# Decoder layer: the experts' first layer computed transposed from fetched weights, norm shifts formed on GpSimd, token numbers on ScalarE

## The chip, the cores and the metric

One core of one Trainium2 chip runs the whole kernel as one program. The metric is the device time of an execution in microseconds (us). TensorE, VectorE, ScalarE, GpSimd and SyncE are called PE, DVE, ACT, POOL and SP in the profile's rows.

## The reference

Input x is 32 sequences of 128 tokens with 128 channels, and a context of the same shape. Three layers follow one another, each added to its input and normalized over the channels:

```
x = layernorm(x + mixer(x))                    # state-space mixer, its convolution's result replaced by ones
x = layernorm(x + attention(x, ctx))           # 8 heads of 16, softmax over the heads
x = layernorm(x + experts(x))
# experts: idx = argmax(softmax(router(x))); only the chosen expert's result is used:
#   h = gelu(x @ w1[idx] + b1[idx])            # 128 -> 512, exact gelu
#   out = (h @ w2[idx] + b2[idx]) * score      # 512 -> 128
```

There are 4096 tokens and 8 experts. All data are float32.

## The kernel before

**Attention stage.** The tokens go through the mixer and the attention in 8 units of four sequences (512 tokens). Five engines run one program each, written out unit by unit (`unit(a)`), and every dependence is a semaphore; the order within `unit` is the order of the work. Unit `a` holds parts of several tokens' units at once: the scores and the softmax of unit a, the second norm of unit a-1, the routing of unit a-2, the mixer's gate and the first norm of units a+1 and a+2. On VectorE each of four sequences j goes through `maximum`, `shift` and `inverse` (the softmax over heads), with `ln2`, `ln1` and `places` between. GpSimd multiplies the exponentials with the inverses (`normalize`, L1075), scales and gates the mixer's output, and raises the variances to the power -1/2 (`ln1_power` L1107, `ln2_power` L1114).

A norm is made in this way: VectorE takes statistics (`layer_norm`, `variance`, L814 to L818), GpSimd makes the reciprocal deviation rs, VectorE makes the shift nb from the mean and rs (`ln1_shift` L884, `ln2_shift` L908), and ScalarE applies both (`normed_x1` L595, `normed_x2` L647). VectorE's `places` forms each token's place in its expert's list (L943 to L945), its score, its number (L951, an addition to the number that lay there two units before) and the list index (L952). GpSimd scatters the tokens by an indirect DMA (L1121) to `expert_lists` in DRAM, a row of 130 numbers for each: the channels, the score, the token's number.

**Between the stages** the lists' lengths become a table of 39 tiles of 128 rows: of tile t the start in `expert_lists` (`tab` row 0) and the expert (row 1).

**Expert stage.** The 39 tiles are taken in groups of three (`GT`); all engines run `group(n, k, par)` in the same software pipeline (`schedule2`: the first five groups and the last four are written out, three rounds of two groups are a loop). SyncE loads the rows of tile t six tiles ahead (`xr`, six slots), when the residual sum of tile t-6 is done. In step t TensorE does this:

```
L513  bias of the first layer into PSUM       # ones3 x bias, bf16 parts
L515  rows of tile t x w1s[expert]            # 128 rows x 512, two passes, w1s and w2s lie in SBUF
L496  transposes the rows of tile t+1
L528  transposes hg (gelu output) of t-1, four blocks
L537, L540  bias and second layer of t-2, four products
```

ScalarE makes the gelu (L708) and copies the transposed rows (L696) and, for the group two before, the normalized output (L717). VectorE copies the transposed hidden layer back (L1027), takes the token number (L1034), forms the residual sum (L1035) and the statistics (L1038), and once a group, in the step s = 1, the variance and a copy of three token numbers to `tix` (L1046). GpSimd makes the power (L1146) and scatters three tiles by `tix` to the output (L1157).

Of the kernel before, what the change touches and what calls it, by code (L numbers as in the profile page):

```python
# [41 lines left out]
CAP = TOK + P  # L42
# [37 lines left out]
def decoder_program(nc, x_t, x_tok, ctx_t, wz_t, wx_t, wdt_t, small, a_log, wout_t, wqkvo_t,  # L80
                    wred_t, wg, w1, w2, b12, consts, out):
    ctx = ExitStack()
    with ctx:
# [3 lines left out]
        def sem(name):  # L87
# [3 lines left out]
        bias_parts = nc.dram_tensor("bias_parts", [3, NE * (FF + P)], BF16, kind="Internal").ap()  # L91
# [10 lines left out]
        w1s = sb("w1s", [P, NE * FF]); w2s = sb("w2s", [P, NE * FC * P])  # L102
        CW = 2 * P + HV + 32 + 4 + 39 * 8 + 4
# [6 lines left out]
        ids = cst[:, o:o + UB]; o += UB  # L110
        tnum = cst[0:1, o:o + NT * NE]; o += NT * NE
# [36 lines left out]
        BW = NE * (FF + P) // P  # L148
        bf = sb("bf", [P, 3, BW]); bp = sb("bp", [P, 3, BW], BF16)
        bias = sb("bias", [P, NE * (FF + P)], BF16)  # L150

        NX = 2 * GT
        xr = sb("xr", [P, NX, ROW]); xrT = sb("xrT", [P, GT, P])

        hg = sb("hg", [P, GT, FF]); hT = sb("hT", [P, GT, FF])
# [15 lines left out]
            "dve act pool rowT rowT_copied hidden gelu hidT hidT_copied y_ready res_ready var3 rstd3 "  # L171
            "shift3 out_ready").split()}
# [4 lines left out]
        rows_in = [sem(f"rows_in{k}") for k in range(NX)]  # L177
        final_out = [sem(f"final_out{k}") for k in range(NX)]
# [32 lines left out]
        def _(sp):  # L211
# [22 lines left out]
            sp.dma_start(bf[:, 0, :], b12).then_inc(S["bias_in"], 16)  # L234
            sp.dma_start(w1s[:, :], w1).then_inc(S["experts_in"], 16)
# [24 lines left out]
            def group(n, k, par):  # L260
                if isinstance(n, int) and n >= NG:
                    return
                for s in range(GT):
# [9 lines left out]
                    sp.dma_start(xr[:, slot, :], lists[bass.ds(at, P), :]).then_inc(rows_in[slot], 16)  # L273

# [8 lines left out]
        def _(pe):  # L283
# [203 lines left out]
            XT, Y = ps[:, 0, 0:P], ps[:, 7, 0:P]  # L487
            pe.wait_ge(S["table_ready"], 1)
            pe.wait_ge(S["experts_in"], 32)
# [8 lines left out]
            experts = {}  # L498
            turn_rows(0, 0, 0)

            def group(n, k, par):
                whole = isinstance(n, int)
                if whole and n == NG - 2 or not whole and par == 1:
                    experts.clear()
                for s in range(GT):
                    t = n * GT + s
                    if not whole or t < NT:

                        e = pe.value_load(tab[0:1, 1, bass.ds(t, 1)], min_val=0, max_val=NE - 1)
                        experts[s] = e  # L510
                        if not whole or t >= GT:
                            at_least(pe, S["gelu"], t - GT + 1)
                        mm(ps[:, 1 + s, :], ones3[:, :], bias[:, bass.ds(e * FF, FF)], start=True, stop=False)  # L513
                        pe.wait_ge(S["rowT_copied"], t + 1)
                        mm(ps[:, 1 + s, :], xrT[:, s, :], w1s[:, bass.ds(e * FF, FF)],  # L515
                           start=False, stop=True).then_inc(S["hidden"], 1)
# [5 lines left out]
                    if not whole or (1 <= t < NT + 1):  # L522
                        sb_ = (s - 1) % GT
                        pe.wait_ge(S["gelu"], t)
                        if not whole or t - 1 >= GT:
                            at_least(pe, S["hidT_copied"], t - GT)
                        for c in range(FC):
                            last = tr(ps[:, 4 + sb_, c * P:(c + 1) * P], hg[:, sb_, c * P:(c + 1) * P], ident)  # L528
                        last.then_inc(S["hidT"], 1)
                    if not whole or (2 <= t < NT + 2):  # L530
                        sc = (s - 2) % GT
                        if sc not in experts:
                            experts[sc] = pe.value_load(tab[0:1, 1, bass.ds(t - 2, 1)], min_val=0, max_val=NE - 1)
                        e = experts[sc]
                        if not whole or t > 2:
                            at_least(pe, S["res_ready"], t - 2)
# [693 lines left out]
```

## Time and profile before

| | |
|---|---|
| median of 3 runs | 398.54 us (398.12 to 402.14) |
| the profiled execution | 398.5 us, its span 396.6 us |
| busy, share of the span | PE 78%, PEld 57%, DVE 70%, ACT 43%, POOL 55% |
| DMA | 19.43 MB, mean 49 GB/s |

The page has the span in 40 slices, 9.9 us each (digits are tenths):

```profile
PE   2305489999999999989999975307999999999910
DVE  2896169888899898998998997331656666566610
ACT  1300356467664767637647331203344434444410
POOL 6502317859388888778866675440033454435561
PEclk9999799999999999999999996557999999999975
```

The attention stage lies in slices 5 to 24, the expert stage in slices 28 to 38, and between them is a chain in which engines wait for one another. PE is TensorE's products, PEclk the clock that it was granted.

### The profile page before, as it was taken

What the parts mean: (1) busy time and instruction counts of PE and PEld (TensorE: products, weight loads), DVE (VectorE), ACT (ScalarE), POOL (GpSimd) and SP (SyncE); (2) the same over time, 40 slices, a digit from 0 to 9 for tenths busy, and PEclk for the clock granted to TensorE, in tenths of its full rate; (3) what the DMA queues carried; (4) which work ended last, traced back from release to release, by engine and by line L of the source; (5) the groups of instructions that cost most, each with busy time, mean ns of one, the idle gap of its engine ahead of it and who ended that gap; (6) DMA issues with size and microseconds to landing.
All of it is one profiled execution on the core that took longest, in us unless ns stands there. A gap on an engine that the chain in (4) does not pass through costs nothing. (4 is left out here: it accounts for less than half of the span.)

```text
span 396.6 us, 7454 instructions
## 1 busy us (share of the span) xinstructions
PE 311.2 (78%) x2306; PEld 224.4 (57%) x2320; DVE 277.5 (70%) x720; ACT 170.6 (43%) x321; POOL 217.5 (55%) x168
## 2 busy tenths in 40 slices
PE   2305489999999999989999975307999999999910
PEld 2104256668766777747776744204777777778700
DVE  2896169888899898998998997331656666566610
ACT  1300356467664767637647331203344434444410
POOL 6502317859388888778866675440033454435561
PEclk9999799999999999999999996557999999999975
DMA  6920120201102021010000000021011111111000
GB/s 195 414 86 23 37 81 0 80 1 23 60 2 92 16 74 34 2 33 23 2 27 2 29 0 29 27 86 37 23 45 50 42 46 51 50 42 42 30 25 0
DMA packets 14629, 19.43 MB, mean 49 GB/s; under 512 B 3425, under 2 KB 9973, under 8 KB 14339
## 3 DMA queue, kind: packets, MB, share of 16 engines
q1 hardware_dynamic: 11622, 14.46, 11.7%
q0 software_dynamic: 2400, 4.30, 3.4%
q8 instruction: 18, 0.29, 0.3%
q10 hardware_dynamic: 576, 0.27, 0.2%
q14 instruction: 13, 0.11, 0.1%
HBM read 14.16 MB, written 5.32 MB: 49 GB/s over the span
## 5 line engine op out<-in xcount | busy, mean ns | idle before, releaser
L1075 POOL TENSOR_TENSOR E<-E,re 128x1024 f32<-128x1024 f32 x31 | 72.7, 2357 | 10.3 <-DVE re L853 10.3
L390 PE MATMUL ps<-E,cst 128*128 128x128 f32 x512 | 64.3, 279 | 5.0 <-ACT E L564 5.0
L390 PEld LDWEIGHTS ps<-E,cst 128*128 128x128 f32 x512 | 59.6, 192 | 10.7 <-ACT E L564 8.4
L1027 DVE COPY hT<-ps 128x512 f32<-128x512 f32 x39 | 27.0, 692 | 35.1 <-PE ps L528 33.4
L708 ACT ACTIVATE hg<-ps 128x512 f32<-128x512 f32 x39 | 23.3, 597 | 60.7 <-PE ps L515 60.7
L564 ACT ACTIVATE E<-E 128x1024 f32<-128x1024 f32 x32 | 33.8, 1056 | 33.4 <-DVE E L843 33.4
L1157 POOL DMA_INDIRECT out<-ot,tix x39 | 38.9, 998 | 12.8 <-issue 10.4
L1146 POOL TENSOR_TENSOR rs<-ve,mh 128x3 f32<-128x3 f32 x13 | 11.5, 882 | 62.8 <-DVE ve L818 62.8
L515 PE MATMUL ps<-w1s,xrT 128*128 x78 | 41.7, 617 | 2.2 <-ACT xrT L696 1.4
L540 PE MATMUL ps<-w2s,hT 128*128 x312 | 43.4, 282 | 0.0
L835 DVE TENSOR_REDUCE mx<-ps 128x128 f32<-128x1024 f32 x32 | 38.3, 1196 | 2.3 <-PE ps L381 2.3
L843 DVE TENSOR_TENSOR E<-ps,mx 128x1024 f32<-128x1024 f32 x32 | 39.1, 1223 | 0.9
L1121 POOL DMA_INDIRECT expert_lists<-x,idx x32 | 32.1, 1004 | 13.4 <-issue 8.2
L540 PEld LDWEIGHTS ps<-w2s,hT 128*128 128x128 f32 x312 | 37.9, 192 | 0.5
L381 PE MATMUL ps<-qbd,kt 64*128 64x512 f32 x128 | 35.9, 639 | 2.3 <-DVE re L853 2.1
L853 DVE RECIPROCAL re<-ps 128x128 f32<-128x128 f32 x32 | 30.6, 957 | 7.8 <-PE ps L390 7.4
L528 PEld LDWEIGHTS ps<-cst,hg 128*128 128x128 f32 x156 | 18.3, 141 | 11.2 <-issue 11.2
L528 PE MATMUL ps<-cst,hg 128*128 128x128 f32 x156 | 23.4, 273 | 0.0
L1089 POOL TENSOR_TENSOR zs<-zs,yd 128x512 f32<-128x512 f32 x12 | 15.3, 1301 | 11.1 <-ACT zs L575 11.1
L717 ACT ACTIVATE ot<-rsd,nb,rs 128x128 f32<-128x128 f32 x39 | 17.5, 490 | 8.4 <-DVE nb L1020 8.4
L403 PE MATMUL ps<-E,vbd 128*32 128x128 f32 x512 | 20.5, 281 | 0.3 <-DVE mx L862 0.3
L403 PEld LDWEIGHTS ps<-E,vbd 128*32 128x32 f32 x512 | 12.2, 109 | 14.7 <-issue 9.1
(179 smaller groups left out, 558.5 us busy)
## 6 DMA issues: line engine op xcount, KB each, us to landing
xr<-expert_lists SPq DMA_DIRECT2D x39, 65.0 KB, 1.8
xt<-in_x_t SPq DMA_DIRECT2D x8, 256.0 KB, 3.4
xk<-in_x_tok SPq DMA_DIRECT2D x8, 256.0 KB, 3.6
ct_in<-in_ctx_t SPq DMA_DIRECT2D x8, 256.0 KB, 3.0
w1s<-in_w SPq DMA_DIRECT2D x1, 2048.0 KB, 9.9
w2s<-in_w SPq DMA_DIRECT2D x1, 2048.0 KB, 14.7
out<-ot,tix POOLq DMA_INDIRECT x39, 2.3
expert_lists<-x,idx POOLq DMA_INDIRECT x32, 2.4
```

The costliest lines, as they stand in the source:

```text
L381: last = mm(ps[:, 2 * (j % 2) + hh, :], kt[half, j, :], qbd[half, u % 2, :, j, :], start=True, stop=True)
L390: last = mm(ps[:, 2 * (j % 2), 0:P], ident, E[:, j, h, :], start=(h == 0), stop=(h == H - 1))
L403: last = mm(CT[pair * 2 * DH:(pair + 1) * 2 * DH, j * P:(j + 1) * P], vbd[:, u % 2, j, at:at + 2 * DH], E[:, j, 2 * pair + odd, :], start= ...
L515: mm(ps[:, 1 + s, :], xrT[:, s, :], w1s[:, bass.ds(e * FF, FF)], start=False, stop=True).then_inc(S["hidden"], 1)
L528: last = tr(ps[:, 4 + sb_, c * P:(c + 1) * P], hg[:, sb_, c * P:(c + 1) * P], ident)
L540: last = mm(Y, hT[:, sc, c * P:(c + 1) * P], w2s[:, bass.ds(e * FF + c * P, P)], start=False, stop=(c == FC - 1))
L564: A(E[:, j, :, :], E[:, j, :, :], ACT.Exp).then_inc(S["exp_ready"], 1)
L835: link(V.tensor_reduce(mx[:, j % 2, :], ps[:, pp:pp + 2, :].rearrange("p g (h q) -> p q (g h)", h=4), AX.X, ALU.max))
L843: V.tensor_tensor(E[:, j, :, :], ps[:, pp:pp + 2, :].rearrange("p g (h q) -> p (g h) q", h=4), mx[:, j % 2, :].unsqueeze(1).to_broadcast([ ...
L1075: G.tensor_tensor(E[:, j, :, :], E[:, j, :, :], re[:, j % 2, :].unsqueeze(1).to_broadcast([P, H, P]), ALU.mult).then_inc(S["attn_ready"], 1)
L1121: G.indirect_dma_start(out=lists, out_offset=bass.IndirectOffsetOnAxis(ap=idx[:, u % 2, t:t + 1], axis=0), in_=x2[:, u % 2, t, :], in_offs ...
L1157: G.indirect_dma_start(out=out, out_offset=bass.IndirectOffsetOnAxis(ap=tix[:, slot:slot + 1], axis=0), in_=ot[:, slot, :], in_offset=None ...
```

## The change

It has three parts.

1. **First layer transposed.** The product is taken the other way round: a 128 by 128 block of w1 is the stationary operand and the transposed rows are the moving one, four times a tile, so that the hidden layer comes out with its 512 features on the partitions, in four blocks. It needs no transpose behind the gelu. The stationary blocks have to lie at fixed places, so SyncE loads the tile's w1 from DRAM into one of six slots `w1t`, behind the tile's rows; the expert is found from the row's address (`CAP` is a power of two now). The first bias has become four columns beside w1, and VectorE adds it from PSUM into `hp`, from which ScalarE makes the gelu. The second layer's result alternates between two PSUM banks, and its weights' offset is read in the step that uses it.
2. **Norm shifts.** `variance` stores minus the mean, and GpSimd multiplies it with rs behind its power. In the expert stage the shift stays on VectorE.
3. **Token numbers.** ScalarE writes them (`ids` plus `base[u]`) in `normed_x2`, and copies them to `tnew` in the expert stage, in `copy_rows`; before slots are used again it waits for VectorE's copy to `tix` (`ids_kept`).

```diff
-CAP = TOK + P
+CAP = 2 * TOK
+WROW = FF + FC
...
-        BW = NE * (FF + P) // P
+        BW = NE
...
-            sp.dma_start(w1s[:, :], w1).then_inc(S["experts_in"], 16)
...
                     sp.dma_start(xr[:, slot, :], lists[bass.ds(at, P), :]).then_inc(rows_in[slot], 16)
+                    row = at // CAP * P
+                    sp.dma_start(w1t[:, slot, :], w1b[bass.ds(row, P), :]).then_inc(w1_in[slot], 16)
...
# TensorE, group
-                        e = pe.value_load(tab[0:1, 1, bass.ds(t, 1)], min_val=0, max_val=NE - 1)
-                        experts[s] = e
+                        slot = par * GT + s
+                        pe.wait_ge(w1_in[slot], 16 * (k + 1))
                         if not whole or t >= GT:
-                            at_least(pe, S["gelu"], t - GT + 1)
-                        mm(ps[:, 1 + s, :], ones3[:, :], bias[:, bass.ds(e * FF, FF)], start=True, stop=False)
+                            at_least(pe, S["biased"], t - GT + 1)
                         pe.wait_ge(S["rowT_copied"], t + 1)
-                        mm(ps[:, 1 + s, :], xrT[:, s, :], w1s[:, bass.ds(e * FF, FF)],
-                           start=False, stop=True).then_inc(S["hidden"], 1)
+                        for c in range(FC):
+                            last = mm(ps[:, 1 + s, c * P:(c + 1) * P], w1t[:, slot, c * P:(c + 1) * P],
+                                      xrT[:, s, :], start=True, stop=True)
+                        last.then_inc(S["hidden"], 1)
...
-                        for c in range(FC):
-                            last = tr(ps[:, 4 + sb_, c * P:(c + 1) * P], hg[:, sb_, c * P:(c + 1) * P], ident)
-                        last.then_inc(S["hidT"], 1)
...
+                        e = pe.value_load(tab[0:1, 1, bass.ds(t - 2, 1)], min_val=0, max_val=NE - 1)
+                        Y = ps[:, 4 + (par * GT + s) % 2, 0:P]
...
# ScalarE
+                    A(x2[:, u % 2, :, P + 1], ids, ACT.Identity, bias=base[:, u:u + 1])
...
+                if not isinstance(t, int) or t >= NX:
+                    at_least(act, S["ids_kept"], n - 1)
+                A(tnew[:, slot:slot + 1], xr[:, slot, P + 1:ROW], ACT.Identity)
                 A(xrT[:, s, :], ps[:, 0, 0:P], ACT.Identity).then_inc(S["rowT_copied"], 1)
...
# VectorE
-                V.tensor_tensor(mv[:, 0], st[:, :, 1], st[:, :, 4], ALU.add)
+                V.scalar_tensor_tensor(mv[:, 0], mv[:, 1], 0.5, st[:, :, 1], ALU.mult, ALU.subtract)
...
-                    V.scalar_tensor_tensor(nb[:, :], mv[:, 0], -0.5, rs[:, :], ALU.mult,
-                                           ALU.mult).then_inc(S["ln1_shift"], 1)
...
-                    link(V.tensor_scalar(x2[:, par, :, P + 1], x2[:, par, :, P + 1], float(2 * UT), None, ALU.add))
...
-                        V.tensor_copy(hT[:, sb_, :], ps[:, 4 + sb_, :]).then_inc(S["hidT_copied"], 1)
+                        V.tensor_tensor(hp[:, s, :].rearrange("p (c q) -> p c q", c=FC),
+                                        ps[:, 1 + s, :].rearrange("p (c q) -> p c q", c=FC),
+                                        w1t[:, slot, FF:WROW].unsqueeze(2).to_broadcast([P, FC, P]),
+                                        ALU.add).then_inc(S["biased"], 1)
...
-                        V.tensor_copy(tnew[:, slot:slot + 1], xr[:, slot, P + 1:ROW])
...
-                        link(V.tensor_copy(tix[:, lo:lo + GT], tnew[:, lo:lo + GT]))
+                        V.tensor_copy(tix[:, lo:lo + GT], tnew[:, lo:lo + GT]).then_inc(S["ids_kept"], 1)
...
# GpSimd, behind ln1_power (and the same behind ln2_power)
+                    pool.wait_ge(S["ln1_rstd"], u + 1)
+                    G.tensor_tensor(nb[:, :], mv[:, 0], rs[:, :], ALU.mult).then_inc(S["ln1_shift"], 1)
```

## Rows read from the trace of the kernel before

**Rows 1.** Busy time by engine in the expert stage: us, count; granted clock, DMA share, GB/s.

```profile
core 0: us, PE busy (x) PEld busy (x) DVE busy (x) ACT busy (x) POOL busy (x), PEclk, DMA share, GB/s
268.50:380.00 111.50, 105.89 (x650) 80.25 (x663) 66.21 (x246) 44.99 (x115) 44.87 (x47) 0.98 0.16 41
```

**Rows 2.** Timeline of TensorE, one tile: start, us, engine, line, operation, tiles, count.

```profile
318.47 0.27 PE L496 MATMUL ps<-cst,xr 128*128 128x128 f32 x1
318.58 0.60 PE L528 MATMUL ps<-cst,hg 128*128 128x128 f32 x4
319.01 0.22 PE L537 MATMUL ps<-bias,ones 128*128 x1
319.07 1.11 PE L540 MATMUL ps<-w2s,hT 128*128 x8
320.01 0.38 PE L513 MATMUL ps<-bias,ones 128*128 x1
320.23 1.02 PE L515 MATMUL ps<-w1s,xrT 128*128 x2
321.09 0.27 PE L496 MATMUL ps<-cst,xr 128*128 128x128 f32 x1
```

**Rows 3.** Timeline: first layer of tiles 0 and 37, last power but one.

```profile
269.94 1.06 PE L515 MATMUL ps<-w1s,xrT 128*128 x1 [0.92 <-ACT xrT L696]
...
369.21 0.59 PE L515 MATMUL ps<-w1s,xrT 128*128 x1
...
373.38 0.88 POOL L1146 TENSOR_TENSOR rs<-ve,mh 128x3 f32<-128x3 f32 x1 [3.18 <-DVE ve L818]
```

**Rows 4.** Timeline of GpSimd and VectorE in the attention stage.

```profile
134.18 1.04 POOL L1114 TENSOR_TENSOR rs<-ve,mh 128x4 f32<-128x4 f32 x1 [0.95 <-DVE ve L818]
...
137.53 4.70 POOL L1075 TENSOR_TENSOR E<-E,re 128x1024 f32<-128x1024 f32 x2
...
142.88 1.01 POOL L1107 TENSOR_TENSOR rs<-ve,mh 128x4 f32<-128x4 f32 x1 [0.65 <-DVE ve L818]
143.85 2.35 POOL L1075 TENSOR_TENSOR E<-E,re 128x1024 f32<-128x1024 f32 x1
144.33 1.90 DVE L951 TENSOR_SCALAR x<-x 128x4 f32<-128x4 f32 x1
...
164.05 2.23 DVE L908 SCALAR_TENSOR_TENSOR nb<-mv,rs 128x4 f32<-128x4 f32 x1
```

**Rows 5.** Groups by line: shapes, count | busy us, mean ns | idle before.

```profile
L708 ACT ACTIVATE hg<-ps 128x512 f32<-128x512 f32 x39 | 23.3, 597 | 60.7 <-PE ps L515 60.7
L696 ACT ACTIVATE xrT<-ps 128x128 f32<-128x128 f32 x39 | 10.6, 272 | 13.8 <-PE ps L496 13.8
L899 DVE TENSOR_TENSOR xs<-ps,x1r 128x512 f32<-128x512 f32 x8 | 5.5, 692 | 3.1 <-PE ps L415 2.0 <-DVE pr L936 1.1
L1089 POOL TENSOR_TENSOR g<-zs,yd 128x512 f32<-128x512 f32 x4 | 5.0, 1264 | 15.1 <-DVE zs L867 15.1
L662 ACT ACTIVATE er<-df 128x32 f32<-128x32 f32 x8 | 1.8, 221 | 2.4 <-DVE df L916 2.4
L952 DVE TENSOR_SCALAR idx<-r 128x4 uint32<-128x4 f32 x8 | 1.4, 170 | 0.3
```

**Rows 6.** Timeline: second layer, token numbers, last scatter of one group.

```profile
321.69 1.11 PE L540 MATMUL ps<-w2s,hT 128*128 x8
...
324.35 0.17 DVE L1046 COPY tix<-tnew 128x3 uint32<-128x3 uint32 x1
...
328.29 0.98 POOL L1157 DMA_INDIRECT out<-ot,tix  x1 [0.30 <-issue]
```

**Rows 7.** DMA issues of the page: count, KB each, us to landing.

```profile
xt<-in_x_t SPq DMA_DIRECT2D x8, 256.0 KB, 3.4
...
out<-ot,tix POOLq DMA_INDIRECT x39, 2.3
```

**Rows 8.** Timeline of SyncE's queue, first six row loads of the expert stage.

```profile
266.54 5.85 SPq L273 DMA_DIRECT2D xr<-expert_lists  x6
```

**Rows 9.** Timeline of ScalarE, first normalized unit.

```profile
43.71 0.49 ACT L595 ACTIVATE x<-xs,nb,rs 128x128 f32<-128x128 f32 x1 [1.43 <-DVE nb L884]
```

More of the change, by code:

```diff
@@ L170, in decoder_program @@
             "gate_exp onehot pos_ready idx_ready pads_out pad_ready counts table_ready "
-            "dve act pool rowT rowT_copied hidden gelu hidT hidT_copied y_ready res_ready var3 rstd3 "
-            "shift3 out_ready").split()}
+            "dve act pool rowT rowT_copied hidden biased gelu y_ready res_ready var3 rstd3 "
+            "shift3 out_ready ids_kept").split()}
         xt_in = [sem(f"xt_in{p}") for p in range(2)]
@@ L177, in decoder_program @@
         rows_in = [sem(f"rows_in{k}") for k in range(NX)]
+        w1_in = [sem(f"w1_in{k}") for k in range(NX)]
         final_out = [sem(f"final_out{k}") for k in range(NX)]
@@ L521, in group @@
                             turn_rows(t + 1, k if par == 0 else k + 1, (1 - par) * GT)
[L522 to L526, printed above, removed]
[L527 to L529 removed]
                     if not whole or (2 <= t < NT + 2):
                         sc = (s - 2) % GT
[L532 to L536, printed above, removed]
[L537 to L538 removed]
+                        e = pe.value_load(tab[0:1, 1, bass.ds(t - 2, 1)], min_val=0, max_val=NE - 1)
+                        Y = ps[:, 4 + (par * GT + s) % 2, 0:P]
+                        if not whole or t > 3:
+                            at_least(pe, S["res_ready"], t - 3)
+                        mm(Y, ones3[:, :], bias[:, bass.ds(e * P, P)], start=True, stop=False)
+                        pe.wait_ge(S["gelu"], t - 1)
                         for c in range(FC):
@@ L703, in group @@
                     t = n * GT + s
+                    if not whole or t + 1 < NT:
+                        copy_rows(t + 1, n + (s + 1) // GT, (s + 1) % GT, (par * GT + s + 1) % NX)
                     if not whole or t < NT:
-                        act.wait_ge(S["hidden"], t + 1)
+                        act.wait_ge(S["biased"], t + 1)
                         if not whole or t >= GT:
-                            at_least(act, S["hidT"], t - GT + 1)
-                        A(hg[:, s, :], ps[:, 1 + s, :], ACT.Gelu).then_inc(S["gelu"], 1)
-                    if not whole or t + 1 < NT:
-                        copy_rows(t + 1, (s + 1) % GT)
+                            at_least(act, S["y_ready"], t - GT + 1)
+                        A(hT[:, s, :], hp[:, s, :], ACT.Gelu).then_inc(S["gelu"], 1)
                     if s < 2 and (not whole or 2 <= n):
@@ L1187, in constants @@
     return np.ascontiguousarray(np.concatenate(
-        [np.eye(P, dtype=f), before, hmask, rank, ids, tnum, rest], 1))
+        [np.eye(P, dtype=f), before, hmask, rank, ids, base, tnum, rest], 1))
 def kernel(x, ctx_1024, L0_attn_W_in, L0_attn_conv_w, L0_attn_conv_b, L0_attn_W_x, L0_attn_W_dt,
```

72 lines of the change are left out of this document (30 added, 42 removed).

## The prediction

> **What bounds the kernel now.** I read the profile by stages, since its two halves have different limits. In the expert stage, from 268.5 to 380 us, the sum of busy times has TensorE at 105.89 of 111.50 us and VectorE, ScalarE and GpSimd far below [rows 1]. One tile there, followed on TensorE by the starts of its instructions, has no hole: the row transpose at 318.47, four transposes of the gelu output at 318.58, the bias of the second layer at 319.01, its eight passes at 319.07, the bias of the first layer at 320.01, its two long passes at 320.23, and the next row transpose at 321.09 [rows 2]. So a clean tile costs 2.62 us of TensorE alone. Over the stage it is a little more: from tile 0's first-layer product at 269.94 to tile 37's at 369.21 are 99.27 us, 2.683 a tile [rows 3]; 37 clean tiles are 96.9, so 2.3 us are start and loop overhead, which I keep. What follows tile 37 (VectorE's last variance but one, GpSimd's power at 373.38 [rows 3], scatters behind one another, and the end at 396.6) moves as a block.
>
> The attention stage is different. TensorE is dense there too, but one unit of it can be followed through GpSimd: the second norm's power at 134.18, the gate, two products that end at 142.23, VectorE's variance, the first norm's power at 142.88, a third product from 143.85 to 146.20 [rows 4]. GpSimd waits only for VectorE between them, and VectorE waits for GpSimd: the token-number addition (L951) begins at 144.33, has four elements and takes 1.90 us, until GpSimd's product is over [rows 4]. This ping-pong sets the unit.
>
> **The expert stage, part by part.** The transposed first layer takes away four transposes (318.58 to 319.01: 0.43), the first bias (320.01 to 320.23: 0.22) and the two long passes (320.23 to 321.09: 0.86) [rows 2]. It adds four products of 128 by 128, which are the shape of the second layer's: eight passes, 0.94 by the step from 319.07 to 320.01. A clean tile is then 0.11 (row transpose) + 0.94 + 0.06 (second bias) + 0.94 = 2.05 us instead of 2.62.
>
> Is anything else late at 2.05? VectorE's copy of 512 columns goes; the bias addition that comes has as many and reads one PSUM and one SBUF operand, as the residual addition L899 does in 0.69 [rows 5]: nothing, except that it now stands between product and gelu. From a tile's product to its second layer are two tiles, over 4 us, for 0.69 and a gelu of 0.60 [rows 5]. ScalarE gets one small instruction a tile, 0.22 by L662 [rows 5]; its copy of the row is 0.27 [rows 5], and it has room.
>
> The new wait is on ScalarE, and the gelu of the tile before is queued behind it: before it copies the first row of a group it waits for VectorE's copy of the token numbers, which stands behind the variance of the tile before. In the trace that copy (L1046) begins at 324.35, lasts 0.17 and ends 2.83 us after its step's second layer began at 321.69 [rows 6]; without the number copy that the change takes off VectorE some 0.1 less, 2.75. In the new step the second layer begins 1.1 us after the tile's first product; plus 2.75, plus 0.22 and 0.27 on ScalarE, plus a tenth to TensorE: the next product can begin 4.45 after, TensorE wants it at 4.1. That is 0.35 a group, 0.12 a tile. The wait of L1046 itself, for the scatter three groups back: the third scatter begins 3.94 after it (328.29 against 324.35) and lands 2.3 later [rows 6, 7], 6.2 us, just inside a group of 6.5.
>
> So 37 tiles are 37 x (2.05 + 0.12) + 2.3 = 82.6 us instead of 99.27: **16.7 less**. The chain from tile 37's product to the power is 4.17 now [rows 3] and about 3.75 then: 0.4 less.
>
> SyncE has two loads a tile. A row load costs its queue (5.85 - 0.33) / 5 = 1.1 us with its value read [rows 8]; a second issue with its address I put at 0.7, so 1.8 a tile: inside 2.17. The weights are 258 KB; the nearest row is xt, 256 KB, 3.4 us to landing [rows 7]. The first one is issued about 0.7 after the row load at 266.54 [rows 8] and lands at 270.6, where the product now begins at 269.94: 0.7 more, once. For later tiles the slot is a loop of six tiles: product, two tiles, residual sum (2.7 after them), SyncE (1.4), landing L, that is 6p = 2p + 4.2 + L, p the time of a tile. With L of 3.4, p could be 1.9: hidden, with little in hand. It is no longer hidden from L = 4.5 (p = 2.17).
>
> The 2 MB load of the first layer at the start and four fifths of the bias memset go too, with two small copies of VectorE: nothing, as VectorE's chain for the state, which ends later, and the loads before them in the queue hide them, and nothing is added if that cover is gone.
>
> Expert stage: -16.7 - 0.4 + 0.7 = **-16.4**.
>
> **The attention stage.** The two shifts leave VectorE and stand behind GpSimd's powers, both on the loop above. What a product of 128 by 4 costs GpSimd no row shows. From below: 512 columns take 1.26 [rows 5], 1024 half of 4.70 [rows 4], so a line through both leaves 0.18 at no columns. From above: the power of the same shape, 1.04 [rows 4]. I take 0.2 and 0.05 for its own semaphore, 0.25, because it is the same operation as the lower rows. Two a unit, in some five units whose loop goes through GpSimd: +2.5; by the upper bound 5 x 2 x 1.09 = +10.9. What VectorE saves is mostly lost in waiting for GpSimd: in a usual unit the shift is out of the way before the second product ends, and the variance waits for that end anyway. In one unit the shift (L908) came just after that product had begun and took 2.23 us [rows 4]; it can't any more, and I count -1.7, since GpSimd then waits for the variance as in other units. At the start ScalarE waited 1.43 for the first shift, which stood on VectorE behind another unit's gate [rows 9]: -1.4 on the first unit's chain. The token numbers cost ScalarE 0.22 a unit [rows 5], in its waits, but 0.2 on the last unit's chain, with 0.1 for the shift there: +0.3.
>
> L951 itself: the row shows 1.90, the sum counts nothing for it, because I expect L952, the next instruction and another scalar operation with one input, to wait in its place. No row shows L952 meeting GpSimd's product. Without that wait VectorE would be 1.2 us earlier in each of five units, -6. The Trainium skill, SBUF — State Buffer, section Who interferes with whom, says that copies, casts and scalar operations may take the port pair that VectorE shares with GpSimd, and that whoever comes second waits for the whole instruction; by that L952 waits and the gain is nothing, by L952's own row (0.17 in the mean of eight [rows 5]) it is 6 us. The trace's 1.90 on L951 agrees with it, no run so far shows L952.
>
> Attention stage: +2.5 - 1.7 - 1.4 + 0.3 = **-0.3**.
>
> Sum: 398.5 (the profiled execution; span 396.6 and 1.9 around it, and the median of the runs is the same 398.54) - 16.4 - 0.3 = **382 us**.
>
> **The rivals.** A, the fetch sets the pace: landings of 4.5 to 6.5 us, because weights, rows and scatters now share the engines (65 + 258 KB a tile of 2.17 us are some 150 GB/s in, against 41 in this stage now [rows 1]). For it: six slots leave 1 us. Against: the 3.4 of xt. At L = 5.5, p = 2.43: +9.6, 391. B, the same loop on the other side: it makes the kernel slower once 37(p - 2.17) exceeds 16.7 + 4, p = 2.73, L = 6.7; at L = 7.5 it is 2.93, +28, 410. No load of this size in the trace comes near that [rows 7]. C, GpSimd's product costs what its power does: +8.4, 390. D, L952 doesn't wait: -6, 376; then "VectorE without both" is worth something by itself.
>
> **How the numbers follow.** My forecast has 0.58 (376 to 388: the group wait 0 to twice its size, the loop overhead halved or doubled, the attention stage 3 us either way), A 0.14, B 0.07, C 0.09, D 0.12. Within 1% is 394.5 to 402.5, about what can be told from no change. Faster: all of D, nearly all of the forecast (0.57) and of C (0.08), three quarters of A: 0.87. Within: the rest of the forecast, of A and C, and 0.02 of B: 0.08. Slower: 0.05 of B. The range is 374 to 393; it leaves out B, a quarter of A and the tail of D.
>
> **What would show it.** On TensorE a first layer of eight passes, 0.94, and steps of 2.05 between row transposes, one in three 0.3 to 0.4 longer with ScalarE's copy behind L1046; no transposes of the gelu output; the power of the last group but one near 357. If instead TensorE waits for w1t, A or B. On GpSimd two small products a unit of 0.2, and L952 taking 1 to 2 us. The prediction is wrong if the tile's step exceeds 2.4, if the small products exceed 0.5, or if L952 stays at 0.17.

## The result and the profile after

The changed kernel takes **385.07 us** (median of 4 runs, 384.50 to 385.40) against 400.34 us for the kernel before on the same chip (4 runs): a ratio of 0.9617, 95% interval 0.9548 to 0.9687. Run again later beside other kernels it took 384.83 us (6 runs), 0.9597 (0.9558 to 0.9635) of a before of 402.59. The forecast was 382 us, in a range of 374 to 393. The profiled execution of after took 384.5 us, with a span of 382.6 us against 396.6: 14.0 less. By stages: the last scatter to the lists begins at 261.40 instead of 261.91 (0.5 less), from there to tile 0's first product are 7.92 us instead of 8.03, tile 0 to tile 37 take 86.36 instead of 99.27 [rows 3] (12.9 less), tile 37 to the power 3.71 instead of 4.17 (0.5 less), and the rest, 23.2 us, is the same.

The expert stage first, the window that answers to [rows 1]: columns are busy us and count by engine, granted clock, DMA share, GB/s.

```profile
core 0: us, PE busy (x) PEld busy (x) DVE busy (x) ACT busy (x) POOL busy (x), PEclk, DMA share, GB/s
268.50:370.00 101.50, 88.25 (x702) 82.97 (x701) 62.77 (x208) 55.12 (x157) 47.42 (x49) 0.92 0.55 147
```

TensorE is no longer full: 88.25 of 101.50 us where it had 105.89 of 111.50. A clean tile is what was forecast, and a little shorter. The timeline of TensorE, one tile (start, us, engine, line, operation, tiles):

```profile
302.96 1.06 PE L516 MATMUL ps<-xrT,w1t 128*128 128x128 f32 x8
303.86 0.27 PE L500 MATMUL ps<-cst,xr 128*128 128x128 f32 x1
303.97 0.22 PE L531 MATMUL ps<-bias,ones 128*128 x1
304.02 1.11 PE L534 MATMUL ps<-w2s,hT 128*128 x8
```

From first-layer product to first-layer product such a step takes 2.00 us (2.62 in [rows 2]). The next product should have begun at 304.96. It begins at 305.24, and the full timeline shows why:

```profile
304.53 0.17 DVE L1029 COPY tix<-tnew 128x3 uint32<-128x3 uint32 x1
...
304.82 0.20 ACT L693 ACTIVATE tnew<-xr 128x1 uint32<-128x1 f32 x1 [0.58 <-DVE tix L1029]
...
304.93 0.26 ACT L694 ACTIVATE xrT<-ps 128x128 f32<-128x128 f32 x1
305.24 0.97 PEld L516 LDWEIGHTS ps<-xrT,w1t 128*128 128x128 f32 x8 [0.29 <-ACT xrT L694]
...
306.35 0.23 PE L531 MATMUL ps<-bias,ones 128*128 x1
...
306.56 1.15 PE L534 MATMUL ps<-w2s,hT 128*128 x8
...
309.06 0.23 PE L531 MATMUL ps<-bias,ones 128*128 x1 [0.34 <-issue]
```

This is the forecast's group wait: ScalarE's copy of the token number (L693) waits for VectorE's copy of three (L1029), and the row copy stands behind it. The last three rows are something that the forecast has only as overhead. TensorE's own sequencer is late: in the step that follows (305.24 to 307.55; below it is called the group's second step, as it ends in the group's second first-layer product) the second layer begins 0.21 after its bias instead of 0.05, and one step later the bias at 309.06 waits for nothing but the sequencer, whose read of the expert's number (L527, the read itself 0.32) begins at 308.3 and is over at 308.9. That step takes 2.63. In the list of waits (engine, line, what it waited for, total us, times, longest) the first of these has a size:

```profile
ACT tnew L693 <- DVE tix L1029: 9.3, 11, 1.4
...
DVE tix L1029 <- DMA out<-ot,tix: 2.5, 3, 1.1
```

Where tile 0, tile 37 and the power stand, to be read against [rows 3]:

```profile
269.32 2.08 PE L516 MATMUL ps<-xrT,w1t 128*128 128x128 f32 x8 [0.78 <-DMA w1t<-in_w1b]
...
355.68 1.06 PE L516 MATMUL ps<-xrT,w1t 128*128 128x128 f32 x8
...
359.39 0.88 POOL L1133 TENSOR_TENSOR rs<-ve,mh 128x3 f32<-128x3 f32 x1 [2.48 <-DVE ve L815]
```

The first product takes 2.08 us where a later one takes 1.06. That is the granted clock, in stretches of 2 us of after:

```profile
272.00:274.00 2.00, 1.84 (x8) 1.87 (x9) 0.13 (x1) 1.93 (x3) 0.00 (x0) 0.50 0.70 185
274.00:276.00 2.00, 1.45 (x7) 1.08 (x7) 0.69 (x1) 1.00 (x3) 0.00 (x0) 0.50 0.70 180
276.00:278.00 2.00, 2.00 (x11) 1.94 (x11) 0.69 (x1) 0.59 (x3) 0.00 (x0) 0.50 0.49 148
278.00:280.00 2.00, 2.00 (x11) 2.00 (x10) 0.65 (x2) 0.41 (x1) 0.00 (x0) 0.50 0.00 0
280.00:282.00 2.00, 2.00 (x20) 1.99 (x19) 1.00 (x2) 1.00 (x3) 0.00 (x0) 0.98 0.32 43
```

and the stretches of before in which it rose there:

```profile
270.00:272.00 2.00, 2.00 (x4) 0.66 (x3) 0.00 (x0) 0.74 (x2) 0.00 (x0) 0.50 0.23 52
272.00:274.00 2.00, 1.70 (x7) 0.69 (x6) 0.00 (x0) 0.71 (x3) 0.00 (x0) 0.85 0.27 63
```

The clock is at its lower level (0.5, 1.2 GHz) when the stage begins, in both. Before, long passes filled TensorE from 270 to 272 and the clock rose in the next stretch. Now the first tiles leave holes (1.45 and 1.84 of 2 us busy), and the clock rises only after 276 to 280 were full. Tiles 0 to 4 take 2.84, 2.81, 3.97, 2.55 and 2.00 us, 14.17 together; before, the first five took 12.87.

The attention stage: one unit on GpSimd, then VectorE's index operation beside its third product.

```profile
133.57 1.04 POOL L1099 TENSOR_TENSOR rs<-ve,mh 128x4 f32<-128x4 f32 x1 [0.84 <-DVE ve L815]
134.69 0.20 POOL L1101 TENSOR_TENSOR nb<-mv,rs 128x4 f32<-128x4 f32 x1
...
143.74 2.36 POOL L1058 TENSOR_TENSOR E<-E,re 128x1024 f32<-128x1024 f32 x1
143.95 2.17 DVE L934 TENSOR_SCALAR idx<-r 128x4 uint32<-128x4 f32 x1
...
147.06 2.36 POOL L1058 TENSOR_TENSOR E<-E,re 128x1024 f32<-128x1024 f32 x1 [0.96 <-DVE re L850]
```

The new products take 0.20 each, with 0.08 ahead of them for the power's own semaphore. L934 (L952 before, 0.17 in [rows 5]) takes 2.17 in four units, until GpSimd's product is over: it has taken the place of L951. At the start ScalarE now has its first shift in time: its first normalization begins at 42.20 and waits for nothing, against 43.71 after 1.43 [rows 9].

```profile
42.20 1.64 ACT L589 ACTIVATE x<-xs,nb,rs 128x128 f32<-128x128 f32 x4
```

### The profile page after: what moved, and what is told of

It reads as the page before. It is cut to its first block and busy times, and to the rows that moved or that the text cites. A ratio compares the mean times of both kernels' runs of the same rounds, so it can differ in the third digit from the quotient of the medians.

```text
span 382.6 us, 7549 instructions
## 1 busy us (share of the span) xinstructions
PE 296.1 (77%) x2358; PEld 229.6 (60%) x2359; DVE 266.3 (70%) x655; ACT 181.2 (47%) x368; POOL 217.5 (57%) x184
## 5 line engine op out<-in xcount | busy, mean ns | idle before, releaser
L394 PE MATMUL ps<-E,cst 128*128 128x128 f32 x512 | 65.7, 282 | 5.0 <-ACT E L558 5.0
L394 PEld LDWEIGHTS ps<-E,cst 128*128 128x128 f32 x512 | 60.8, 195 | 10.7 <-ACT E L558 8.0
L516 PE MATMUL ps<-xrT,w1t 128*128 128x128 f32 x312 | 45.7, 293 | 5.1 <-ACT xrT L694 2.6
L516 PEld LDWEIGHTS ps<-xrT,w1t 128*128 128x128 f32 x312 | 41.0, 205 | 8.0 <-issue 4.5
L534 PE MATMUL ps<-w2s,hT 128*128 x312 | 44.5, 287 | 0.2 <-ACT hT L709 0.2
L1008 DVE TENSOR_TENSOR hp<-ps,w1t 128x512 f32<-128x512 f32 x39 | 27.0, 691 | 20.5 <-PE ps L516 19.9
L1108 POOL DMA_INDIRECT expert_lists<-x,idx x32 | 32.4, 1013 | 12.9 <-issue 8.3
L840 DVE TENSOR_TENSOR E<-ps,mx 128x1024 f32<-128x1024 f32 x32 | 39.1, 1223 | 0.9
L709 ACT ACTIVATE hT<-hp 128x512 f32<-128x512 f32 x39 | 24.6, 630 | 12.2 <-DVE hp L1008 11.6
L693 ACT ACTIVATE tnew<-xr 128x1 uint32<-128x1 f32 x39 | 7.9, 203 | 41.4 <-PE ps L500 32.1
L1018 DVE SCALAR_TENSOR_TENSOR rsd<-ps,xr 128x128 f32<-128x128 f32 x39 | 13.6, 349 | 13.5 <-PE ps L534 12.3
L407 PEld LDWEIGHTS ps<-E,vbd 128*32 128x32 f32 x512 | 12.4, 110 | 14.3 <-issue 10.1
L335 PEld LDWEIGHTS ps<-wout,g 128*128 128x128 f32 x128 | 18.1, 223 | 4.7 <-POOL g L1083 3.2
```

The lines of the kernel that those rows point to most:

```text
L394: last = mm(ps[:, 2 * (j % 2), 0:P], ident, E[:, j, h, :], start=(h == 0), stop=(h == H - 1))
L516: last = mm(ps[:, 1 + s, c * P:(c + 1) * P], w1t[:, slot, c * P:(c + 1) * P], xrT[:, s, :], start=True, stop=True)
L534: last = mm(Y, hT[:, sc, c * P:(c + 1) * P], w2s[:, bass.ds(e * FF + c * P, P)], start=False, stop=(c == FC - 1))
L840: V.tensor_tensor(E[:, j, :, :], ps[:, pp:pp + 2, :].rearrange("p g (h q) -> p (g h) q", h=4), mx[:, j % 2, :].unsqueeze(1).to_broadcast([ ...
L1008: V.tensor_tensor(hp[:, s, :].rearrange("p (c q) -> p c q", c=FC), ps[:, 1 + s, :].rearrange("p (c q) -> p c q", c=FC), w1t[:, slot, FF:WR ...
L1108: G.indirect_dma_start(out=lists, out_offset=bass.IndirectOffsetOnAxis(ap=idx[:, u % 2, t:t + 1], axis=0), in_=x2[:, u % 2, t, :], in_offs ...
```

## The experiments

All start from the changed kernel but the second, and each stands beside runs of the kernel before on its own chip. The last scatter and "tile 0 to 37" come from each kernel's own timeline.

| kernel | median us | ratio to before (95%) | last scatter | tile 0 to 37 |
|---|---|---|---|---|
| after | 385.07 | 0.9617 (0.9548 to 0.9687) | 261.40 | 86.36 |
| expert part only | 387.73 | 0.9655 (0.9602 to 0.9709) | 265.42 | 85.20 |
| attention part only | 399.35 | 0.9940 (0.9911 to 0.9970) | 261.77 | 100.18 |
| numbers late | 382.50 | 0.9539 (0.9493 to 0.9585) | 261.42 | 84.02 |
| warm start | 383.43 | 0.9587 (0.9537 to 0.9637) | 258.74 | 84.20 |
| both late | 378.57 | 0.9450 (0.9391 to 0.9509) | 261.38 | 80.15 |
| index by reduction | 382.99 | 0.9590 (0.9563 to 0.9618) | 258.58 | 85.72 |
| weights fetched twice | 392.29 | 0.9816 (0.9780 to 0.9853) | 261.84 | 92.96 |
| more products | 387.42 | 0.9703 (0.9675 to 0.9731) | 263.64 | 86.36 |
| together | 377.39 | 0.9408 (0.9366 to 0.9449) | 258.37 | 77.70 |
| shifts back | 385.40 | 0.9587 (0.9545 to 0.9628) | 260.83 | 86.88 |
| numbers back | 385.66 | 0.9616 (0.9572 to 0.9660) | 261.27 | 86.51 |
| after, again | 384.83 | 0.9597 (0.9558 to 0.9635) | 259.51 | 86.04 |

Six profiles have the attention stage of after, unaltered (after, numbers late, warm start, both late, fetched twice, after again); their last scatter is at 258.74 to 261.84. A single profile of that stage says nothing below 3 us. Its parts say more, and are used below.

**The two halves apart.** Expert part only:

```
+ ln1_shift, ln2_shift on VectorE, in their old places
- G.tensor_tensor(nb, mv[:, 0], rs, mult)        # and nb2
+ V.tensor_scalar(x2[:, par, :, P + 1], x2[:, par, :, P + 1], 2 * UT, None, add)
- A(x2[:, u % 2, :, P + 1], ids, Identity, bias=base[:, u:u + 1])
```

> The changed kernel with the attention stage's edits taken back: both norm shifts stand on VectorE again, where they stood, and VectorE forms the token numbers of the lists; the experts' first layer stays transposed. Theory (the expert stage carries the change, the attention stage's edits cancel to about half a microsecond): 385.1 + 0.5 = 385.6 us, between 384.5 and 387, with the last scatter to the lists near 261.9 instead of 261.4 and the first-layer product of tile 0 near 269.8. Rival 1 (GpSimd's products and the blocked index operation cost something that another edit gives back): under 382. Rival 2 (VectorE's relief is worth several microseconds): 389 or more.

Measured: 387.73, 0.7 above the theory's interval, with the last scatter at 265.42. One of the two shifts stood behind GpSimd's product again; the timeline of VectorE:

```profile
165.98 2.25 DVE L905 TENSOR_TENSOR nb<-mv,rs 128x4 f32<-128x4 f32 x1
```

and its unit took 27.32 us, not the 25.74 of before. Attention part only, the same edits the other way round on the kernel before:

> The kernel before with only the attention stage's edits: norm shifts on GpSimd beside the powers, token numbers of the lists by ScalarE; the experts' first layer as before. Theory: 0.3 to 0.5 us less than the kernel before, which no timing of it can tell from nothing: a ratio between 0.99 and 1.005; in the trace the units one after another 24.0 to 24.4 us apart by the second norm's power, the unit that took 25.7 before back at 24.3, and the index operation of the lists taking 1 to 2 us in most units. Rival 1 (GpSimd pays for its products on the loop): 5 us more, the units 24.9. Rival 2 (without the token numbers VectorE is free sooner): 5 us less, the index operation at 0.17.

Measured: 0.9940, 2.6 us less than before, more than the theory and inside its range of ratios. The units are 24.0 to 24.35 apart as expected, and L937, the index operation, takes 2.17 in four of them. So the expert part carries 14.3 us of the change (387.73 against 401.98). The attention part carries 2.6 by this run; by the ratio of the expert part alone, 0.9655, against the 0.9617 and 0.9597 of after, it carries 1.5 or 2.3. The 387.73 of the first run lies between the theory (up to 387) and rival 2 (389 or more), and rival 2 is wrong in the mechanism: VectorE's last operation still waits.

**Which edit of the attention part.** Shifts back on VectorE, with the numbers left to ScalarE; then numbers back on VectorE, with the shifts left on GpSimd (the lines above, one pair at a time).

> The changed kernel with the two norm shifts of the attention stage back on VectorE, where they stood; all else as changed. Theory (the shifts' move is what the attention stage gains: the first unit's shift stood behind another unit's gate, and now and then one stands behind GpSimd's product for 2.2 us, against 0.3 a usual unit for the products on GpSimd): 2 to 3 us more than the changed kernel in the same job, usual units of 24.0, one unit of 25.7 to 27.3, the first second-norm power 1 to 3 us later. Rival 1 (the token numbers' move is what gains): no change. Rival 2 (the products cost GpSimd more than they save): 1 us less or better.

> The changed kernel with the lists' token numbers formed on VectorE again, one scalar addition a unit as before; all else as changed. Theory (the next scalar operation waits for GpSimd's product in any case): within 1 us of the changed kernel in the same job, the addition taking 1.9 to 2.2 us in four units and the index operation behind it 0.17. Rival (the two wait one after the other, or the addition delays what ScalarE's copy doesn't): 1.5 us more or over.

Measured: 385.40 and 385.66 against 384.83 of after beside them: 0.6 and 0.8 more, intervals overlapping. Neither edit alone is worth what both are; for the shifts the theory (2 to 3 us) is a miss. In the run with shifts back the units are 23.94 to 24.0, and no shift of a second norm took more than 0.28 (two of the first norm took 1.23, as in before). Its first seven second-norm powers lie 1.6 us closer together than those of after (140.72 against 142.28), and the first of them begins 1.9 later than the mean of the runs with shifts on GpSimd: the two nearly cancel. A second norm's shift that meets GpSimd's long product is seen in both profiles that lack both edits; what decides it was not tried. In the run with the numbers back, VectorE's timeline has the addition waiting and the index free, as expected:

```profile
143.84 2.18 DVE L935 TENSOR_SCALAR x<-x 128x4 f32<-128x4 f32 x1
...
146.04 0.17 DVE L936 TENSOR_SCALAR idx<-r 128x4 uint32<-128x4 f32 x1
```

One part is plain over all profiles: the first unit's second power begins at 86.19, 88.14 and 86.81 in the three with shifts on VectorE and at 83.88 to 85.36 in the eleven with shifts on GpSimd, 87.0 against 84.9 in the mean.

**The wait for the numbers.**

```
  def copy_rows(t, n, s, slot):
-     at_least(act, S["ids_kept"], n - 1)
-     A(tnew[:, slot:slot + 1], xr[:, slot, P + 1:ROW], Identity)
      A(xrT[:, s, :], ps[:, 0, 0:P], Identity)
  ...
+     at_least(act, S["ids_kept"], n - 1)       # tile t, its own step
+     A(tnew[:, slot:slot + 1], xr[:, slot, P + 1:ROW], Identity)
      act.wait_ge(S["biased"], t + 1); A(hT ... Gelu)
```

> The changed kernel with ScalarE's copy of a tile's token numbers, and its wait for VectorE's copy of three groups of them, moved behind the row copy: from before the copy of the tile's row to before the gelu of the same tile. Theory (the wait costs its group's first step 0.4 us and, as TensorE's sequencer loses its lead there, the second step 0.3 us more, when the expert's number is read from memory): steps of 2.0 throughout, groups of 6.0 to 6.3 instead of 6.75, the last set by the scatters' landing 6.2 after the variance: 5 to 8 us less, 377 to 380. Rival 1 (the read of the expert's number costs 0.3 a group whatever the wait does): groups of 6.35, 4.5 to 5 us less, 380 to 381, with the second step of a group still 2.3. Rival 2 (ScalarE or VectorE is late by itself, the named wait only comes last): under 1 us less.

Measured: 382.50, tile 0 to 37 in 84.02: 2.3 us less by the trace, a third of what the theory expected, and none of its 377 to 380. ScalarE's wait is gone, and nine tiles in a row run at 2.00. But the list of waits has another in its place:

```profile
DVE tix L1028 <- DMA out<-ot,tix: 7.5, 6, 1.7
```

VectorE's copy of the numbers waits for the scatters of three groups back, 7.5 us instead of 2.5, and its bias addition waits behind it. With groups near 6.0 the scatters' landing, which the forecast had at 6.2, is late, and the landing itself has gone from 2.4 to 2.8. The next run moves that copy too:

```
- if s == 1: variance(...); wait final_out; V.tensor_copy(tix, tnew)
+ if s == 1: variance(...)
+ if s == 2: wait final_out; V.tensor_copy(tix, tnew)
```

> The changed kernel with two moves: ScalarE's copy of a tile's token numbers (and its wait for VectorE's copy of three groups of them) from before the row copy to before the gelu, as in the run before; and VectorE's copy of a group's token numbers, with its wait for the scatters' landing, one step later, from behind the variance to the end of the third step. Theory (with the first wait gone, the copy of the numbers waited for the scatters, which land 6.2 to 7 us after the variance they follow, and held up VectorE's bias addition behind it; one step later it has 2 us to spare): groups of 6.0 to 6.2 us instead of 6.75, 7 to 9 us less than the changed kernel, 376 to 378. Rival 1 (another 0.3 a group stays where TensorE's sequencer reads the expert's number): groups of 6.3, 380. Rival 2 (the scatters' chain on GpSimd sets the pace whatever waits for it): as without the second move, 382.5.

Measured: 378.57, tile 0 to 37 in 80.15, 6.2 less than in after: between the theory (376 to 378) and rival 1 (380). The wait is at 2.7, near its size in after, and ScalarE's for the numbers at 0.3, once:

```profile
DVE tix L1030 <- DMA out<-ot,tix: 2.7, 3, 1.8
```

Of the 6.2 the group wait is 5.0: the steps that end in a group's first product are at 2.00 to 2.01. The first five tiles give 1.0 (13.14 instead of 14.17). What TensorE's sequencer costs stays. Behind the first five tiles the steps are together still 3.0 longer than 2.00 each, where after has 3.1 beside the wait; it sits in fewer and longer steps, the longest 2.84, and groups take 6.26 in the mean from tile 6 to tile 36, nearer to rival 1's 6.3. From 276 to 356 us its products stood still for more than 0.15 us only twice (0.48 and 0.20, both at the second layer's bias); in after they did so eleven times, ten of them in front of a group's first product.

**The start.**

```
+ for _ in range(18): mm(ps[:, 7, 0:P], ident, ident)    # after table_ready, before tile 0
```

> The changed kernel with 18 products of the identity by itself on TensorE ahead of tile 0, in the hole from 261.9 to 268 us in which it waits for the first row; nothing reads their result. Theory (tiles 0 to 4 took 2.84, 2.81, 3.97 and 2.55 us because the granted clock stayed at 0.5 until 279, and it stays there as these tiles leave holes): the clock is 1.0 from tile 0 on, the five steps fall to 2.0 to 2.4, 3 us less, 382. Rival 1 (the first tiles wait for rows and weights that land 1.66 us apart, and for ScalarE): 1 us less, steps 0 to 2 at 2.6 and more at full clock. Rival 2 (the clock falls again in the gaps, or the products end after the first row is there): no gain, or 1 to 2 us more.

Measured: the timeline of stretches has the clock where the theory wants it, from before tile 0 (267.23) on:

```profile
262.00:264.00 2.00, 2.00 (x13) 2.00 (x13) 0.00 (x0) 0.00 (x0) 0.00 (x0) 0.62 0.00 0
264.00:266.00 2.00, 1.61 (x15) 1.42 (x14) 0.00 (x0) 0.00 (x0) 0.00 (x0) 1.00 0.40 61
266.00:268.00 2.00, 1.03 (x7) 0.84 (x8) 0.00 (x0) 0.37 (x2) 0.00 (x0) 1.00 0.75 206
```

The first five tiles take 11.12 instead of 14.17, so the low clock costs 3.1 us there. Tile 0 to 37 is only 2.2 shorter: the groups, now earlier, met the scatters' landing (VectorE waited 3.7 us for it, 2.5 in after), and one product waited 1.61 for the copies behind it, where no such wait of after is longer than 0.92. The median, 383.43 between 380.21 and 385.52, does not settle the rest.

**The index operation.**

```
+ V.tensor_scalar(r4[:, 3, :], r4[:, 1, :], -CAP, NE * CAP, mult, add)     # in choose
- V.scalar_tensor_tensor(r4[:, 3, :], r4[:, 1, :], -CAP, r4[:, 2, :], mult, add)
- V.tensor_scalar(idx, r4[:, 3, :], NE * CAP, None, add)
+ V.tensor_reduce(idx, r4[:, 2:4, :].rearrange("p k t -> p t k"), X, add)
```

> The changed kernel with VectorE's last operation on the lists' indices, a scalar addition that waits 2.17 us for the end of GpSimd's product in four units, formed as a reduction over two rows instead (pos, and the expert's offset formed earlier by a scalar operation in the step that chooses the expert); reductions did not wait for GpSimd in any trace so far. Theory (the second case of the forecast, VectorE 2 us sooner at the following reciprocal, for which GpSimd then waits 0.96 before its last product): the reduction takes 0.2, GpSimd's wait goes, units of 23.3 instead of 24.3, 4 us less in four units, 381. Rival 1 (TensorE is full in these units and sets the 24.3): the reduction takes 0.2 and the units stay within 0.2: no change. Rival 2 (the next scalar operation waits in its place, as in this change): no change, with another operation at 2 us.

Measured: the reduction takes 0.13 and waits for nothing, on VectorE:

```profile
142.99 0.13 DVE L934 TENSOR_REDUCE idx<-r 128x4 uint32<-128x8 f32 x1
...
144.89 1.22 DVE L832 TENSOR_REDUCE mx<-ps 128x128 f32<-128x1024 f32 x1 [0.90 <-PE ps L385]
```

Two of the three units that took 24.30 to 24.35 go to 24.0, none to 23.3, and the last row says why: VectorE, 2 us sooner, waits 0.90 for TensorE's scores. TensorE sets 24.0. From the first second-norm power to the last are 160.15 us instead of 162.04, but the last unit alone differs by 1.7 between profiles of the stage of after, unaltered; to the seventh power are 141.38 instead of 142.28, 0.9 less. The ratio, 0.9590, can't be told from the 0.9617 and 0.9597 of after. The theory's 4 us is out, and rival 1, no change, is nearest. The edit also took away another wait. In two later units of after (the other at 236.33), and of before as well, it is not the index that waits but the operation ahead of it, which has two inputs in SBUF:

```profile
213.41 2.32 DVE L928 SCALAR_TENSOR_TENSOR r<-r 128x4 f32<-128x4 f32 x1
```

In the other units L928 takes 0.16.

**GpSimd's price.**

```
+ for k_ in range(5): G.tensor_tensor(nbx[:, ..., :], mv[:, 0], rs, mult)   # ahead of nb, and of nb2
```

> The changed kernel with five more of GpSimd's small products (128 by 4) ahead of each of the two norm shifts of a unit; nothing reads them. Theory (a product costs 0.20 us, all of it on the loop between GpSimd and VectorE): 10 more a unit, 2.0 us a unit in five to seven units, 10 to 14 us more, 395 to 399, units of 26.3. Rival 1 (TensorE fills these units, and GpSimd's time is mostly cover): under 4 us more. Rival 2 (products behind one another overlap and cost half): 5 to 7 us more.

Measured: 387.42, 2.4 to 2.6 above the medians of after (3.4 and 4.2 by the ratios), and units of 24.75. A further product takes 0.16, ten of them 1.6 a unit, and the unit grows by 0.4: nearest is rival 1, under 4 us. GpSimd's products now run without a gap, since the reciprocal was done before:

```profile
145.58 0.81 POOL L1094 TENSOR_TENSOR nbx<-mv,rs 128x4 f32<-128x4 f32 x5
...
146.49 4.68 POOL L1059 TENSOR_TENSOR E<-E,re 128x1024 f32<-128x1024 f32 x2
```

The third product begins late enough for the index operation to be over (145.94, 0.17), so its wait and GpSimd's 0.96 behind it both vanish. What GpSimd loses ahead of that product, it mostly had to lose behind it.

**The fetch.**

```
- sp.dma_start(w1t[:, slot, :], w1b[bass.ds(row, P), :])
+ sp.dma_start(w1t[:, slot, :, :], w1b[bass.ds(row, 2 * P), :].rearrange("(k p) f -> p k f", k=2))
```

> The changed kernel with twice the bytes fetched for each tile: the weights of its expert and of the next one in one load of 516 KB, of which the second half is not read. Theory (a tile of 2.33 us, six slots, product to refetch 2 tiles and 4.2 us: 6p = 2p + 4.2 + L, hidden up to a landing L of 5.1 us; at 147 GB/s and a DMA share of 0.55 now, twice the weights come close to what the engines move, and L should be 4.5 to 6): 1 to 6 us more, 386 to 391, and the time of a tile follows (4.2 + L) / 4 where that is over 2.33. Rival 1 (the fetch is hidden with room to spare, L below 4.5): no change. Rival 2 (the queue saturates and L grows past 7): p of 2.8 and more, over 400.

Measured: 392.29, 1.3 over the theory's interval. The page's DMA issues (KB each, median us to landing) and the waits:

```profile
w1t<-in_w1b SPq DMA_DIRECT2D x39, 516.0 KB, 4.5
xr<-expert_lists SPq DMA_DIRECT2D x39, 65.0 KB, 3.5
...
out<-ot,tix POOLq DMA_INDIRECT x39, 3.9
```

```profile
ACT tnew L693 <- DVE tix L1029: 15.2, 11, 2.1
DVE tix L1029 <- DMA out<-ot,tix: 8.1, 7, 1.7
...
PE ps L516 <- DMA w1t<-in_w1b: 2.0, 2, 1.7
```

The landing of 4.5 is in the theory's range, and a tile of 2.51 (92.96 / 37) is not what its loop gives, (4.2 + 4.5) / 4 = 2.18. TensorE waits for weights twice, 2.0 us in all. What grows is the landing of the scatters, 2.4 to 3.9, and with it the two waits on the numbers. So the weights are hidden with room, and their traffic is paid for by another transfer on the same engines.

**Together**: the two moves of "both late", with VectorE's copy of the numbers later still (at the start of the next group but one), the warm start, the index by reduction, and

```
+ for t in range(GT): sp.dma_start(w1t[:, t, :], w1b[...])     # before the wait for the lists
```

> The changed kernel with what the runs so far point to, together: the token numbers copied before the gelu instead of before the row copy; VectorE's copy of a group's numbers, with its wait for the scatters, at the start of the next group but one (4 us later than in the changed kernel); 18 unread products on TensorE ahead of tile 0; the lists' indices formed by a reduction; and the first three tiles' weights fetched as soon as the table is there, ahead of the wait for the lists. Theory: tiles of 2.0 us nearly throughout, tile 0 to tile 37 in 76 to 78 us instead of 86.4, 1 us less before tile 0, 2 us less in the attention stage: 371 to 374. Rival 1 (the scatters' chain on GpSimd or the DMA engines set a group of 6.3 whatever waits): 376 to 378. Rival 2 (the first tiles still wait for rows, and the clock falls before them): 375.

Measured: 377.39 (374.43 to 379.02), 7.4 less than after beside it and 0.9408 of before: it beats both kernels, and is outside the theory's 371 to 374. Tile 0 to 37 takes 77.70 as expected. The early fetch is a miss: the first row load is issued 6.4 us after the last scatter began (264.79 and 258.37), with a DMA share of 0.61 in that stretch, where after has 4.65 and 0.29; in the other runs that fetch rows first it is 4.6 to 5.6. Tile 0 begins 9.55 after the scatter, in those runs 7.92 to 9.14. I read that as the weights delaying the lists that they were to overtake; it was not tried apart. The profiled execution is the fastest of six, and what the others spend 1 to 4.6 us on stays open.

## Why the prediction was right, and where not

The sum landed 3 us under the median, and the mechanism of each stage was the one forecast; one term was mis-sized. That the miss is no larger is in part luck: the term's 5.0 us too little stand against 1.9 too much for the tile and 1 to 2 too much for the attention stage. Point by point:

- **Clean tile**: 2.05 forecast, 2.00 measured; 37 tiles, 1.9 us to the good.
- **Group wait**: the 0.35 a group on ScalarE behind VectorE's number copy is there. The steps that end in a group's first product are 0.27 to 0.50 too long, and one near the end, ahead of tile 36 and there behind VectorE's bias addition, is 1.09: 5.0 us in all against 4.4. Moving the copies took these 5.0 off the stage, and 1.2 elsewhere.
- **"2.3 us are start and loop overhead, which I keep"**: the term that failed. Over 37 tiles of 2.00 (74.0) and the group wait (5.0) stand 7.3 us more. 4.2 of it are in the first five tiles (14.17 against 10.0), and the warm start shows 3.1 of these to be the clock; the other 1.1 stays open. 2.5 are in the groups' second steps, where TensorE's sequencer is late: 0.29 to 0.39 each in the six groups of the loop, 0.08 to 0.15 in the others. 0.6 is the one step of 2.63. Before, the 2.3 had other parts: the first five tiles take 12.87 (269.94 [rows 3] to 282.82), 0.2 less than five clean ones, and the steps of the loop are 2.5 too long, its first 3.09:

```profile
282.82 1.02 PE L515 MATMUL ps<-w1s,xrT 128*128 x2
...
309.04 1.10 PE L515 MATMUL ps<-w1s,xrT 128*128 x2
...
312.13 1.11 PE L515 MATMUL ps<-w1s,xrT 128*128 x2
```

  So the loop's part carried over: 2.5 then, 2.6 now (the six second steps and the one of 2.63), and 0.5 in the second steps outside it. The group wait is not its cause, since before has no such wait and "both late", without it, still has 3.0 beyond its 2.00 a step; what would take it away was not tried. The start's part did not carry over: before, long passes had lifted the clock at once, and there was none of it in the 2.3. By this term alone the stage is 5.0 too long, by all three 3.8 (86.36 against 82.6).
- **Tile 37 to the power**: 3.75 forecast, 3.71 measured. The power itself stands at 359.39, not near 357: what the stage lost.
- **Weights**: landing 2.8 (at most 3.3) against the 3.4 taken, hidden as forecast; rivals A and B are out. The price that the forecast didn't see in them is on the scatters: their landing is 2.4 (2.3 before), 2.8 to 3.0 in the three runs with shorter groups, and 3.9 with twice the bytes. No run tries whether the stationary blocks have to lie at fixed places, as is said ahead of the forecast. The first weights are late by 0.78 as forecast (0.7), but tile 0 is not: the row came earlier.
- **GpSimd's two products**: 0.28 with the wait, 0.25 forecast, and rival C (1.04) is out. But 0.56 a unit moved the unit only from 24.0 to 24.33, +1.5 in five units where the sum has +2.5, since GpSimd's wait ahead of its last product fell from 1.18 to 0.96 and the unit has slack of its own.
- **The stalled shift and the first unit**: -1.7 and -1.4 in the sum. ScalarE's first normalization begins 1.51 sooner, and the start of the second powers is 2.1 sooner in the mean over profiles. The stalled unit of 25.74 is 24.34 now; with the expert part alone it came at 27.32, and with the shifts alone back not at all, so its size has no single value. With the sum's -1.7, a start of -2.1 and +1.5 for the products this makes -2.3, and the runs of the halves give -1.5 to -2.6: the stage was worth 1 to 2 us more than the -0.3 of the sum. The single pair of profiles shows only 0.5 of it (last scatter at 261.40 and 261.91), as its last unit is 0.85 longer than before's.
- **L952 in the place of L951**: right, 2.17 in four units where 1 to 2 was forecast. Rival D is out as the change stands. What it priced at 6 us for an operation that doesn't wait is 0.9 over six units of the run with the reduction, and no clear change of its time, as TensorE's 24.0 is next.
- **The base**: the profiled execution of before, 398.5, is among the fastest of that kernel; its medians in four sets of runs were 399.55 to 402.59. From 400.34 the sum's 16.7 would have given 383.6.

On the rule that the forecast weighed: the trace has L934, a scalar operation, waiting out GpSimd's product at 2.17, the shift with two operands in SBUF at 2.25 (expert part only), and reductions and operations with an operand in PSUM at their usual times beside it (L840 at 1.21 to 1.23 in all 32 cases, 22 of them wholly inside a product). The Trainium skill, SBUF — State Buffer, section Who interferes with whom, says that scalar operations can enter a two-port mode, in which VectorE contends with GpSimd, that operations with two SBUF inputs contend with GpSimd's reads, that those with at most one do not outside the two-port modes, and that a reduction never does on this chip. The trace agrees with all four, and the 0.13 of the reduced index with the last.

## What to carry to other kernels

When a stage is made denser, work out again every term that was carried over from the old one, its start above all: here the clock's rise and the time in which a transfer lands had been covered by work that is gone. A small instruction put ahead of a copy on the critical path brings its wait with it; put it behind, and then look for what the wait was hiding, which here was the landing of the scatters. Beside a product of GpSimd a reduction took 0.13 where a scalar addition took 2.17; what that is worth is set by the engine that is next, here TensorE.

## What the runs showed of the hardware that was not expected

- TensorE's granted clock stayed at 0.5 for ten microseconds of a stage in which the engine was 73 to 92% busy in three stretches of 2 us, and rose after two stretches that were full; 18 unread products ahead of the stage brought it to 1.0 before the first tile, and it held through a stretch with 1.03 of 2 us busy.
- With twice the weights (247 GB/s, a DMA share of 0.83, against 147 and 0.55) the small scatters' landing rose from 2.4 to 3.9 us, and the 65 KB row loads' from 2.0 to 3.5: about as much as the large load's own, 2.8 to 4.5.
- VectorE's variance has the same wait in its first step: with both inputs in SBUF it took up to 0.91 us inside a product of GpSimd, and 0.17 outside.
